# A two-layer axial attention kernel: a new prologue for batch 0

**Profiler page.** How to read it: one execution, slowest core, us unless ns; L and a number is a source line. 1 busy time by engine, 2 the same in 40 slices (tenths; PEclk the granted TensorE clock), 3 DMA queues, 4 the chain that set the end, 5 groups by cost and what they waited for, 6 DMA issues and landing times.

```text
span 268.7 us, 8193 instructions
## 1 busy us (share of the span) xinstructions
PE 226.2 (84%) x3276; PEld 198.3 (74%) x3276; DVE 172.9 (64%) x497; ACT 131.0 (49%) x321; POOL 78.2 (29%) x103
## 2 busy tenths in 40 slices
PE   0668767969999899999999999999999998666614
PEld 0547655958897789898989898889898887555613
DVE  7689764147765866587568747874778465743441
ACT  2452153426664566366546565656556555521230
POOL 8170006020442244225421642063315330034000
PEclk9999996899999999999999999999999999985865
DMA  6902110023003210340033003300310131001001
GB/s 247 327 32 49 33 41 2 0 74 86 5 0 89 71 39 0 84 109 3 5 86 105 0 10 86 99 0 15 87 54 0 21 86 51 2 0 41 0 0 39
DMA packets 15966, 13.97 MB, mean 52 GB/s; under 512 B 3536, under 2 KB 15440, under 8 KB 15952
## 3 DMA queue, kind: packets, MB, share of 16 engines
q1 hardware_dynamic: 15136, 12.47, 17.5%
q10 hardware_dynamic: 816, 1.31, 1.3%
HBM read 7.47 MB, written 2.10 MB: 36 GB/s over the span
## 4 chain that ended last, share of the span: by engine, by line
PE 51%; issue 14%; DVE 12%; SPq 8%; POOL 7%; ACT 5%; DMA 1%; POOLq 0%; DVEq 0%
PE bank L777 39%; SPq L243 7%; POOL rstd L298 3%; PE bank L857 2%; PE bank L835 2%; PE bank L866 2%; DMA v_wide<-k_v 1%; PE bank L911 1%; DVE y_out L599 1%; DVE ident L507 1%; PE bank L784 1%; POOL x1b L317 1%; POOL xt_lo L289 1%; PE bank L794 1%; ACT xn L351 1%
## 5 line engine op out<-in xcount | busy, mean ns | idle before, releaser
L298 POOL TENSOR_TENSOR rstd<-var_eps,minus_half 128x2 f32<-128x2 f32 x16 | 11.2, 700 | 105.9 <-DVE var_eps L535 105.9
L359 ACT ACTIVATE k_v<-bank 128x512 f32<-128x512 f32 x32 | 19.1, 598 | 37.0 <-PE bank L777 36.4
L351 ACT ACTIVATE xn<-bank,nbias,rstd 128x256 f32<-128x256 f32 x32 | 16.3, 561 | 26.8 <-DVE nbias L540 26.8
L370 ACT ACTIVATE kv<-bank,head_scale 128x256 f32<-128x256 f32 x64 | 25.1, 480 | 7.8 <-PE bank L835 7.8
L289 POOL TENSOR_TENSOR xt_lo<-xn,xn_hi 128x256 fp32r<-128x256 f32 x16 | 21.7, 1382 | 16.9 <-DVE xn_hi L544 16.9
L835 PE MATMUL bank<-v_wide,k_v 64*32 64x128 f32 x1024 | 18.4, 273 | 5.3 <-issue 3.9
L552 DVE TENSOR_TENSOR kv<-bank,block_mask 128x512 f32<-128x512 f32 x32 | 20.6, 685 | 3.4 <-PE bank L835 3.2
L857 PE MATMUL bank<-kv,q 64*32 64x128 f32 x1024 | 18.9, 275 | 2.5 <-ACT kv L370 1.1
L571 DVE TENSOR_TENSOR o_lo<-bank,o_hi 128x256 fp32r<-128x256 f32 x32 | 14.9, 510 | 9.3 <-ACT o_hi L385 9.3
L835 PEld LDWEIGHTS bank<-v_wide,k_v 64*32 64x32 f32 x1024 | 14.4, 105 | 7.1 <-issue 6.9
L777 PE MATMUL bank<-wout_hi,o_hi 128*128 128x256 f32 x64 | 18.7, 292 | 0.9 <-DVE o_lo L571 0.9
(11 more groups left out here) (163 smaller groups left out, 708.2 us busy)
## 6 DMA issues: line engine op xcount, KB each, us to landing
v_wide<-k_v SPq DMA_DIRECT2D x128, 32.0 KB, 2.0
x_in<-in_x_dram SPq DMA_DIRECT2D x8, 256.0 KB, 2.8
x_res<-in_x_dram SPq DMA_DIRECT2D x8, 256.0 KB, 2.8
out_dram<-y_out SPq DMA_DIRECT2D x8, 256.0 KB, 2.2
wqkv_in<-in_L_conv_w_qkv_dram ACTq DMA_DIRECT2D x1, 768.0 KB, 5.1
wqkv_in<-in_L_conv_w_qkv_dram SPq DMA_DIRECT2D x1, 768.0 KB, 7.2
wout_in<-in_L_conv_w_out_dram SPq DMA_DIRECT2D x2, 256.0 KB, 8.9
wl<-in_L_conv_Wo_dram ACTq DMA_DIRECT2D x1, 256.0 KB, 7.4
```

The source lines that it names most:

```text
L298: pool.tensor_tensor(rstd[k][:, :], var_eps[k][:, :], minus_half[:, :], ALU.pow).then_inc(rstd_ready[k], 1)
L351: last = act.activation(xn[k][:, c, :], norm_bank[k][:, c * TOKENS:(c + 1) * TOKENS], ACT.Identity, bias=nbias[k][:, c:c + 1], scale=rstd[ ...
L359: act.activation(k_v[:, axis, t, :, :].rearrange("p i d -> p (i d)"), src[:, :], ACT.Copy).then_inc(kv_taken, 1)
L370: last = act.activation(kv[axis][:, 1, :, :, :, head // 2, own].rearrange("p t c s e -> p (t c s) e"), kv_bank[1][:, :].rearrange("p (a e) ...
```

**Old kernel.**

- median of 3 runs: 270.9 us
- the profiled execution, its own time: 270.76 us
- span of the profiled execution: 268.7 us
- mean granted clock of TensorE: 0.946 of full speed
- PE busy / weight loads: 226.2 us (84%) / 198.3 us (74%)
- DVE, ACT, POOL busy: 172.9 us (64%), 131.0 us (49%), 78.2 us (29%)

**Computes.**

```python
# layer 0: attention without softmax, 16 heads, along h with (w_qkv0, w_out0) and along w with (w_qkv1, w_out1)
q, k, v = split(x @ w_qkv)
dots = einsum('bhie,bhje->bhij', q, k) * d ** (-0.5)
out = einsum('bhij,bhje->bhie', dots, v) @ w_out
# layer 1: softmax attention along rows and columns, with a distance penalty
q, k, v = x @ Wq.T + bq, x @ Wk.T + bk, x @ Wv.T + bv
r = softmax(q k^T - gw * dist) v      # along w
c = softmax(q k^T - gw * dist) v      # along h
out = (r + c) @ Wo.T + bo
```

**Modification.** The whole prologue is written anew. In the diff a line of "..." marks what is left out.

- **Loads.** The order becomes x, Wq and Wk, w_qkv1, w_qkv0, Wo and Wv, w_out; each of the first four groups is divided between the SP and the ACT queue.
- **Zeroing.** POOL's one memset of v_wide becomes eight, four per axis; those of axis 1 wait until `ident` and `group_avg` are built, those of axis 0 come after the power of batch 0.
- **Batch 0 in plain fp32.** Its key, value and query projections take the loaded weights and the unsplit x. ACT normalises one half of the channels, DVE the other and both turned halves (POOL's `turn(0)` is gone). The scale of q moves into `take_q`. No split of x for batch 0.
- **First values.** ACT issues four of the eight transfers of axis 1 itself, SP the other four.
- **Order.** key_value(0, 1) comes before the second query projection. The transposes of Wo, the bias products and the fold of Wv with Wo move into PE's `attention(0)`; their DVE and ACT parts, the split of w_out and the masks move to places in `attention(0)` and `project(0)`.

```diff
 SP
-            load_x(0)
-            sp.dma_start(wqkv_in[:, 1, :, :], w_qkv1.rearrange("(c p) n -> p c n", p=P)).then_inc(w_loaded[1], 16)
...
+            sp.dma_start(x_in[:, 0, :], x_dram[0, 0:P, :]).then_inc(x_loaded, 16)
+            sp.dma_start(wl1[:, 0, :, :], wq.rearrange("(c p) n -> p c n", p=P)).then_inc(qk_loaded, 16)
+            for axis, w in ((1, w_qkv1), (0, w_qkv0)):
+                sp.dma_start(wqkv_in[:, axis, 0, :], w[0:P, :]).then_inc(w_loaded[axis], 16)
...
             sp.wait_ge(v_cleared, 1)
-            place_v(0, 1)
+            place_v(0, 1, range(NEAR, SEQS))
+            sp.wait_ge(v_cleared, 2)
             place_v(0, 0)
 POOL
-            pool.memset(v_wide[:, :, :, :, :], 0.0).then_inc(v_cleared, 1)
+            def clear(axis):
+                for t in range(TT):
+                    for n in range(0, NEAR, 2):
+                        last = pool.memset(v_wide[:, axis, t, n:n + 2, :], 0.0)
+                last.then_inc(v_cleared, 1)
+            pool.wait_ge(consts_ready, 1)
+            clear(1)
             pool.wait_ge(iota_done, 6)
             inverse_root(0, 0)
-            turn(0)
+            clear(0)
 ACT
+            high_qkv(1)
+            normalise_first()
+            high_qkv(0)
+            take_kv(0, 0)
             high_fold(g_hi, 1)
-            for i in range(TILES):
-                take_kv(0, i)
-            take_q(0, 0)
-            take_q(0, 1)
-            high_fold(wvo_hi, 3)
+            take_kv(0, 1)
+            place_first()
+            take_kv(0, 2)
+            high_out()
+            take_kv(0, 3)
+            act.wait_ge(consts_ready, 2)
+            take_q(0, 0, DIM ** -0.5)
             mask_kv(0, 1)
+            take_q(0, 1, DIM ** -0.5)
...
 (attention(0), after take_even(0, 0))
+                    high_fold(wvo_hi, 3)
 DVE
+            coefficients(0, 0)
+            dve.tensor_scalar(xn[0][:, 1, :], first_bank[1][:, TOKENS:2 * TOKENS], rstd[0][:, 1:2], nbias[0][:, 1:2],
+                              ALU.mult, ALU.add).then_inc(first_half_ready, 1)
...
+            for c in (1, 0):
+                last = dve.tensor_copy(xt_first[:, c, :].rearrange("p (w h) -> p w h", w=SIDE), by_axis(xn[0][:, c, :], 0))
+            last.then_inc(turned, 1)
             low_qkv(1)
-            coefficients(0, 0)
-            split_xn(0, 0)
             low_qkv(0)
             low_fold(g_lo, g_hi, 1)
...
+            make_mask(0)
             mask_kv(0, 1)
...
 (attention(0): statistics(0, 1), take_odd(0, 1), then)
+                    take_wo()
                 spread(0, b + 1)
+                    low_out()
+                    take_columns()
                 mask_kv(b, 0)
...
                 take_odd(b, 0)
+                    low_values_weights()
                 split_o(b, 1)
                 split_o(b, 0)
+                    make_mask(1)
 (end of project(0), after split_xn(1, 0))
+                    make_mask(2)
 PE
+            def first_kv(i):
...
+                plain(proj_bank[i][:, :], [(x_first[:, c, t * P:(t + 1) * P], wqkv_in[:, axis, c, DIM:3 * DIM]) for c in range(CC)]
+                      ).then_inc(kv_proj, 1)
+            transpose_first()
+            group_mean(0, 0)
+            pe.wait_ge(qk_loaded, 2 * 16)
+            fold_g(0, 0)
+            group_variance(0, 0)
+            fold_g(0, 1)
+            fold_g(1, 0)
+            fold_g(1, 1).then_inc(fold_ready, 1)
+            for i in range(TILES):
+                first_kv(i)
+            first_q(0)
+            key_value(0, 1)
             pe.wait_ge(q_taken, 1)
+            first_q(1)
 (attention(0): transpose_x(1), queries(0, 1), then)
+                    transpose_wo()
                 group_mean(0, b + 1)
+                    fold_biases()
+                    group_variance(0, b + 1)
                 key_value(b, 0)
+                    fold_values()
                 queries(b, 0)
```

More of the change, by code:

```diff
@@ L451, in _, with normalise_first, place_first, high_out @@
             act.activation(head_f[:, :], head_i[:, :], ACT.Copy).then_inc(head_ready, 1)
[L452 to L458, removed]
+            def normalise_first():
+                act.wait_ge(coef_ready[0], 1)
+                act.activation(xn[0][:, 0, :], first_bank[0][:, 0:TOKENS], ACT.Identity,
+                               bias=nbias[0][:, 0:1], scale=rstd[0][:, 0:1]).then_inc(xn_ready[0], 1)
+            def place_first():
+                act.wait_ge(v_cleared, 1)
+                act.wait_ge(kv_taken, TT)
+                for s in range(NEAR):
+                    tokens = slice(s * SIDE, (s + 1) * SIDE)
+                    act.dma_start(v_wide[tokens, 1, :, s % NEAR, :], k_v[tokens, 1, :, 1, :]).then_inc(v_placed[1], 16)
+            def high_out():
+                act.wait_ge(wout_loaded, 32)
+                act.activation(wout_hi[:, :, :, :].rearrange("p a c n -> p (a c n)"),
+                               wout_in[:, :, :, :].rearrange("p a c n -> p (a c n)"), ACT.Copy).then_inc(w_hi_done, 1)
             def high_fold(dst, step):
@@ L513, in statistics @@
                 for c in range(CC):
[L514 removed]
+                    src = first_bank[c] if k == 0 and isinstance(b, int) and b == 0 else norm_bank[k]
+                    last = dve.bn_stats(moments[k][:, c, :], src[:, c * TOKENS:(c + 1) * TOKENS])
                 last.then_inc(norm_step[k], 1)
@@ L990, in project, with plain, transpose_first @@
                     project_q(b + 1, 1)
-            pe.wait_ge(consts_ready, 1)
-            transpose_x(0)
+            def plain(dst, pairs):
+                for n, (a, b) in enumerate(pairs):
+                    last = pe.matmul(dst, a, b, start=(n == 0), stop=(n == len(pairs) - 1))
+                return last
+            def transpose_first():
+                pe.wait_ge(consts_ready, 1)
+                for t in range(TT):
+                    pe.wait_ge((x_loaded, x_half_loaded)[t], 16)
+                    for c in range(CC):
+                        last = pe.transpose(first_bank[c][:, c * TOKENS + t * P:c * TOKENS + (t + 1) * P],
+                                            x_in[:, t, c * P:(c + 1) * P], ident[:, :])
+                last.then_inc(xt_ready[0], 1)
@@ new lines, in fold_g @@
+            def fold_g(m, e):
+                return pe.matmul(y_bank[:, m * DIM:(m + 1) * DIM], wl1[:, 0, e, m * P:(m + 1) * P], wl1[:, 1, e, :],
+                                 start=(e == 0), stop=(e == CC - 1))
+            def first_kv(i):
+                axis, t = tile_of(i)
+                x_first = xt_first if axis == 0 else xn[0]
+                if i == 0:
+                    pe.wait_ge(w_loaded[1], 32)
+                    pe.wait_ge(xn_ready[0], 1)
+                    pe.wait_ge(first_half_ready, 1)
+                if i == TT:
+                    pe.wait_ge(w_loaded[0], 32)
+                    pe.wait_ge(turned, 1)
+                plain(proj_bank[i][:, :], [(x_first[:, c, t * P:(t + 1) * P], wqkv_in[:, axis, c, DIM:3 * DIM]) for c in range(CC)]
+                      ).then_inc(kv_proj, 1)
@@ L995, in _, with first_q @@
+            def first_q(i):
+                axis = 1 - i
+                x_first = xt_first if axis == 0 else xn[0]
+                for m in range(CC):
+                    last = plain(q_bank[i][:, m * TOKENS:(m + 1) * TOKENS],
+                                 [(wqkv_in[:, axis, c, m * P:(m + 1) * P], x_first[:, c, :]) for c in range(CC)])
+                last.then_inc(q_proj, 1)
+            transpose_first()
             group_mean(0, 0)
+            pe.wait_ge(qk_loaded, 2 * 16)
+            fold_g(0, 0)
@@ L996, in _ @@
             group_variance(0, 0)
-            pe.wait_ge(l1_loaded, 4 * 16)
-            for e in range(CC):
-                for o in range(CC):
-                    last = pe.transpose(kv_bank[1][:, e * DIM + o * P:e * DIM + (o + 1) * P], wl1[:, 3, o, e * P:(e + 1) * P], ident[:, :])
-            last.then_inc(wot_ready, 1)
-            for m in range(CC):
-                for e in range(CC):
-                    last = pe.matmul(y_bank[:, m * DIM:(m + 1) * DIM], wl1[:, 0, e, m * P:(m + 1) * P], wl1[:, 1, e, :],
-                                     start=(e == 0), stop=(e == CC - 1))
```

184 lines of the change are left out of this document (105 added, 79 removed).

**Effect.** Faster: a run takes 3.0% less time than it did.

The changed kernel takes 262.77 us (median of 4 runs, 261.85 to 264.33) beside 270.78 us (4 runs): a ratio of 0.970, 95% interval [0.964, 0.977]. It is faster by 8.0 us; 7.1 were forecast. A second set of runs gave 262.82 us and 0.969 [0.963, 0.974]. The profiled execution took 261.93 us, its span is 259.9.

What follows compares the result with a forecast made beforehand. No single engine bounds the first 33 us, a chain through the prologue into batch 0 does. 13.1 - 0.4 - 5.2 + 0.6 + 1.1 - 0.2 - 1.9 = 7.1 off 270.76: 263.6 us said, range 258.9 to 268.2.

Steps and rivals of the forecast that it cites:

- (b): From queries(0, 1) to key_value(0, 0), with take_wo and the bias products now between: 6.6 us instead of 1.39, 5.2 lost.
- up to key_value(0, 1): Prologue until key_value(0, 1) starts: at 20.4 us instead of 33.53, 13.1 gained.
- (a): Between key_value(0, 1) and queries(0, 1), with first_q(1) and the transposes now there: 3.3 us instead of 2.87, 0.4 lost.
- (c): From key_value(0, 0) to batch 1's first projection: DVE's spread is done earlier, 0.6 us gained.
- (d): Batch 1's first projections: full clock instead of 0.50, between nothing and 2.2 us, the middle taken, 1.1 gained.
- (e): Moved masks: make_mask(1) before the residual sum, 0.2 us lost; make_mask(2) before the statistics for batch 2, 1.9 lost.
- Start: Kernel start: ident done at about 3.1 us, PE waiting for x, which lands at 4.0 instead of 4.94.
- Projections: Batch 0's plain fp32 projections: from 10.8 to 20.3 us, 0.43 per product of 256 columns, 0.9 added for the first tile.
- the slower case: Rival, chance 0.04: PE stays at 1.2 GHz through fp32 projections and folds, losing 13.6 us, 277.3 in all.
- POOL and DVE get in each other's way: Rival at the start, chance 0.12: x as late as today (+0.9), four memsets in DVE's way (+1.3), 265.8 us.

Runs made afterwards that it cites:

- memset run: The kernel before with one edit, its single memset waiting until ident and group_avg are built: four executions of 268.0, 268.7, 273.1 and 274.3 us.
- values first: Changed kernel with Wo transposed early, plus the fold of Wv with Wo ahead of key_value(0, 0) and the bias products behind it: 258.81 us, ratio 0.957.
- again: The changed kernel run once more without an edit: 262.82 us.
- Wo early: Changed kernel with Wo transposed behind the second fp32 tile and copied out by DVE ahead of the fold of g: 259.94 us, ratio 0.961.
- masks: Changed kernel with the first column mask built where DVE waits for the bias products, the second ahead of split_o(0, 0): 261.3 us, ratio 0.967.
- one memset: Changed kernel with POOL's single memset of v_wide back ahead of the constants: 266.38 us, ratio 0.982.
- splits undone: Changed kernel with batch 0 projected from split weights and split x, and with POOL's turn: 269.54 us, ratio 0.9945.
- x on one queue: Changed kernel with both halves of x issued by SP and Wk first on ACT's queue: 263.23 us, ratio 0.971.
- placing by SP alone: Changed kernel with all eight placings of axis 1 issued by SP, none by ACT: 267.77 us, ratio 0.985.

**Why the prediction was right.**

The mechanism held: the start, the fp32 projections and the moved folds each act where the forecast put them, and (b) is the largest loss. That the sum came so near is in part luck. In the profiled executions the steps add up to 6.9 us at key_value(1, 0), against 7.1 forecast, because errors cancel: 1.2 more up to key_value(0, 1), 0.2 less in (a), 2.1 less in (b), 0.9 less in (c), 0.9 more in (d), 0.8 more in (e). Another 1.9 us, which the forecast does not have, come later.

- **Start.** `ident` at 0.29 us and transposes released by x were as forecast; x landed at 3.6, not 4.0. One memset alone moved the start by 2.8.
- **Projections.** Records of 0.44 us (24 from 10.40 to 19.2, eight of them of 256 columns), the first tile at 10.40 against 10.8. The 0.9 allowed for a first tile at half rate was not needed in this execution; in others the first two tiles took up to 5.67 us instead of 3.67. That the gain lies in the splits and the turn, not in PE, was shown by undoing it; its size, 6.7 us, had not been priced alone.
- **key_value(0, 1).** 19.19 in one execution, 20.28 in the next, 20.4 forecast.
- **Step (a)**, 0.4 lost: measured 0.57. **Step (c)**, 0.6 gained: 0.3 lost (6.78 us from key_value(0, 0) to 38.05, against 6.45), mostly because that key_value runs at half rate (1.96 us instead of 1.16).
- **Step (b)**, 5.2 lost, is the term that was mis-sized: it lost 7.25. The wait and its place were right. The 3.1 us were taken from bias products that ran at full rate, and the range's 1.0 for half rate was too little; they took 5.0. (The three terms named for the 6.6 add up to 6.4; group_variance takes the rest.)
- **Step (d)**, 1.1 gained between 0 and 2.2: measured 1.95 (38.05 to 40.97 is 2.92 from start to start, 44.24 to 49.11 in the kernel before 4.87). It made up for less than half of what (b) lost beyond its forecast: the half rate that had lain here lies there now, and the forecast had counted full rate in (b) and, by taking the middle, some half rate here.
- **Step (e).** The first mask, 0.2 lost: nothing (40.97 to 51.57 is 10.60, 49.11 to 59.70 before 10.59). The second mask, 1.9 lost: measured 1.3 between key_value(1, 1) and (1, 0), 7.68 against 6.41. About 1 us was gained again in batch 2, where the kernel before lost it in SP's issues (below); nothing in the change aims at that.
- **The rivals.** Half rate did appear, but for some 7 us in batch 0 and not in the four fp32 tiles and first_q, so the slower case did not come. That POOL and DVE get in each other's way was right as a mechanism (the single memset; the turn beside the weight split), but the four memsets behind the power cost next to nothing: nbias started 0.04 after the power and took 0.16, as DVE's timeline shows:

```profile
9.02 0.16 DVE L580 SCALAR_TENSOR_TENSOR nbias<-gmean,rstd 128x2 f32<-128x2 f32 x1 [0.36 <-POOL rstd L303]
```

**What to carry to other kernels.**

In a prologue the question is what the first useful product waits for: here a dearer product that needed only the loaded operands beat a cheaper one behind splits on two engines. Work that is moved out of a prologue is not free where it lands; price it at both clock levels, and look for the place where its engine waits for a transfer. The clock can add much to a small step: the same 24 records of bias products took 3.1 us at full rate and 5.0 where the clock fell among them.

**What the runs showed of the hardware.**

The granted clock fell to 0.50 with PE's busy time at 2.00 of 2.00 us, in stretches made of weight loads with one moving column and of key_value's small tiles (28 to 34 us above). Of ten profiles with the changed order (all here but the kernel before and its memset run) it fell within batch 0 in nine, all but values first, and in seven of these (again, Wo early, masks, one memset, splits undone, x on one queue, placing by SP alone) once more near the start of batch 1. In the first 62 us of the kernel before it fell once, between 41 and 42; in its tail, as in that of every profile, it falls again (in the kernel before from 239 us on). A spread of about 2 us between executions may come from this; no run shows it. The Trainium skill ties the fall to idle time of PE ("TensorE: Matmul & The Clock Gate", section "HAM oscillation — how this bites in real kernels"). The trace agrees only in part, since with Wo early no idle time stood ahead of the fall.

At the start the column of the granted clock does not fit the durations. It shows 1.00 from 2 to 27 us in the profile after, yet the six records of L1128 take 0.45 us each (7.70 to 10.40) where records of the same 256 columns take 0.23 in first_q (17.34 to 19.19). By these durations PE ran at about half rate there, which is an estimate.

SP's queue now and then takes two to three times its 0.59 us for an issue. In the kernel before, in the first 100 us of its chain of waits, that happened twice on the path, 17 issues apart:

```profile
61.41 1.26 SPq L243
...
87.06 1.87 SPq L243
```

After the change one such issue, 1.22 us at 81.18, remains on the path, ahead of key_value(2, 0), and the distance from (2, 1) to (2, 0) is 6.49 instead of 7.53 us.
